# A CIN kernel on eight cores: layer 1 from four selected lists per block instead of a base list and shifted partner lists

### What does this kernel compute?

```python
# r_inputs: (512, 39, 16) f32; filters f0: (39*39, 128), f1 and f2: (128*39, 128)
x0 = xk = inputs
outs = []
for W in [f0, f1, f2]:
    b, f, d = x0.shape
    g = xk.shape[1]
    z = jnp.einsum('bfd,bgd->bfgd', x0, xk).reshape(b, f * g, d)
    cur = jnp.einsum('bpd,pm->bmd', z, W)
    outs.append(cur)
    xk = cur
y = jnp.sum(jnp.concatenate(outs, axis=1), axis=-1)
```

### Which lines change?

Each row of the 128 now names four fields (lists A, B, C, D), chosen so that the six products of two of its lists, over all rows, hold all 741 pairs. So a block has four selections in place of eight. ScalarE copies A, B and C of each block to SBUF, D stays in PSUM. VectorE makes the six product chunks from these. The squares of all 39 fields are a separate pass: VectorE squares the first 117 rows of list A, ScalarE rounds the head, VectorE writes the rest of 39 rows, and one fp32r pass of 117 rows closes each block. All four lists of block 0 are selected ahead of its chunks; those of block 1 stand between the last chunks of block 0. The loads of the layer-1 weights are six instead of four, `xcol` is loaded ahead of the last w1 groups, GpSimd casts three of the selection matrices before it symmetrises, ScalarE casts none, the head of x1 of block 1 is taken within tile 0, and `sum_d` of tile 0 stands one group later.

```diff
-FULL = 6
+LISTS = 4
+A, B_, C, D_ = range(LISTS)
+FACTORS = [(A, B_), (A, C), (A, D_), (B_, C), (B_, D_), (C, D_)]
+FULL = len(FACTORS)
 PT = FULL + 1
-RES = FULL
-RES_ROW = 32
-RES_TERMS = 3
-RES_PAIRS = F * (F + 1) // 2 - FULL * P
-RES_ROWS = (RES_TERMS - 1) * RES_ROW + RES_PAIRS
+SQ = FULL
+SQ_LOW_AT = 64
+SQ_ROWS = 117
 BW = N // 2
 NB = N // BW
 HEADS = 4
 HW = N // HEADS
 REST_ROW = 64
 ROWS_HL = REST_ROW + F
-SEL = (PT + 1) * P // 4
+SEL = LISTS * P // 4
 SEL_FIRST = 2
 AT_FIRST = SEL_FIRST * P // 4
-W0_PARTS = [(0, 1), (1, 2), (2, 4), (4, 7)]
+W0_PARTS = [(0, 1), (1, 2), (2, 3), (3, 4), (4, 5), (5, 7)]
...
-SHIFT_ORDER = [-1, 0, 1, 2, RES, 3, 4, 5]
-L1_ORDER = [0, 1, 2, 3, 4, RES, 5]
-SHIFTED = [(k, t) for k in range(NB) for t in SHIFT_ORDER]
-SHIFT_AT = {item: u for u, item in enumerate(SHIFTED)}
-AHEAD = 3
-TWO_SHIFTS = [(0, 0), (0, 5)]
-SEL_PARTS = [(-1, 0), (0, 1), (2, 4)]
-SEL_BY_DVE = (1, 2)
-SEL_BY_ACT = (4, PT)
-SYM_AFTER = [[], [0], [1, 2]]
-SPLIT = [(0, -1), (0, 0)]
+SELECTED = [(k, l) for k in range(NB) for l in range(LISTS)]
+SELECT_AT = {item: u for u, item in enumerate(SELECTED)}
+COPIED = {(0, A): 2, (0, C): 3, (0, B_): 5, (1, A): 6, (1, B_): 7, (1, C): 8}
+SEL_PARTS = [A, B_, D_]
 X_PARTS = [(0, AT_FIRST + BW), (AT_FIRST + BW, SEL + N)]
+X1H_AT = {(0, 6): 1}
 X1L_AT = {(1, 1): 1}
 Y1_AT = {(2, 1): 1}
-SUM_AT = {(j + 1, 6): j for j in range(TILES - 2)}
+SUM_AT = {(j + 1, 7 if j == 0 else 6): j for j in range(TILES - 2)}
...
+def rows_and_pairs():
+    rows = [[FIELD_NAMES.index(name) for name in row] for row in ROW_FIELDS.split()]
+    seen = set()
+    pairs = [[] for _ in range(PT)]
+    for r, fields in enumerate(rows):
+        for t, (a, b) in enumerate(FACTORS):
+            pair = frozenset((fields[a], fields[b]))
+            if pair not in seen:
+                seen.add(pair)
+                pairs[t].append((r, fields[a], fields[b]))
+        if r < SQ_ROWS:
+            pairs[SQ].append((r, fields[A], fields[A]))
+    return rows, pairs
...
-            for i in range(NG):
+            for i in range(6):
                 load_w1(sp, i)
             sp.dma_start(xcol[:, :], xcols[:, :]).then_inc(xcol_loaded, 16)
+            for i in range(6, NG):
+                load_w1(sp, i)
             sp.dma_start(xd[:, :], xdiag[:, :]).then_inc(xd_loaded, 16)
...
+            def select_halves(l):
+                pe.wait_ge(sel_ready, 2 * (SEL_PARTS.index(l) + 1))
+                for half in range(2):
+                    at = slice(half * HW, (half + 1) * HW)
+                    if l == A:
+                        pe.wait_ge(rest_ready, half + 1)
+                    pe.matmul(half_bank(l, half)[:, at], sel[:, l, :], xhl[:, at],
+                              start=True, stop=True).then_inc(list_full if half else half_full, 1)
+            def select(k, l):
+                if (k, l) == (0, C):
                     pe.wait_ge(sel_dve_ready, 2)
...
+                if (k, l) == (0, D_):
+                    pe.wait_ge(sel_ready, 2 * len(SEL_PARTS))
+                if (k, l) == (1, A):
+                    pe.wait_ge(late_rest_ready, 1)
+                if (k, l) == (1, C):
+                    pe.wait_ge(copied, COPIED[0, A])
+                if (k, l) == (1, D_):
+                    pe.wait_ge(copied, COPIED[0, B_])
+                pe.matmul(list_bank(k, l)[:, :], sel[:, l, :], xhl[:, cols_of(k)],
+                          start=True, stop=True).then_inc(list_full, 1)
             def layer1(k, t):
                 if k == 0 and t in [a for a, _ in W0_PARTS]:
                     pe.wait_ge(w0sym_ready, [a for a, _ in W0_PARTS].index(t) + 1)
...
                 pe.wait_ge(z_ready, k * FULL + t + 1)
-                mm = pe.matmul(l1out[k], w0sym[:, t, :], z[:, t, cols_of(k)],
-                               start=(t == L1_ORDER[0]), stop=(t == L1_ORDER[-1]))
-                if t == L1_ORDER[-1]:
-                    mm.then_inc(l1_done, 1)
+                pe.matmul(l1out[k], w0sym[:, t, :], z[:, t, cols_of(k)], start=(t == 0), stop=False)
+            def squares(k):
+                if k == 0:
+                    pe.wait_ge(w0sq_ready, 2)
+                pe.wait_ge(sq_rest_ready, k + 1)
+                pe.matmul(l1out[k], w0sq[:, :], zsq[:, cols_of(k)], start=False, stop=True).then_inc(l1_done, 1)
...
-            for item in SHIFTED[:AHEAD]:
-                shift(*item)
+            select_halves(A)
+            select_halves(B_)
+            select(0, C)
+            select(0, D_)
             keep_warm(vbank[2], WARM_GAP)
...
+            layer1(0, 0)
+            layer1(0, 1)
+            layer1(0, 2)
+            select(1, A)
+            layer1(0, 3)
+            select(1, B_)
+            layer1(0, 4)
+            select(1, C)
+            layer1(0, 5)
+            select(1, D_)
+            layer1(1, 0)
+            layer1(1, 1)
+            layer1(1, 2)
+            squares(0)
+            layer1(1, 3)
+            layer1(1, 4)
+            layer1(1, 5)
+            squares(1)
...
-            def copy_half_base(half):
+            def copy_half(l, half):
                 at = slice(half * HW, (half + 1) * HW)
...
+                if l == B_:
+                    act.wait_ge(z_ready, 1)
+                elif half:
+                    act.wait_ge(list_full, 1)
+                else:
+                    act.wait_ge(half_full, 1)
+                act.activation(lists[:, l, at], half_bank(l, half)[:, at], ACT.Copy).then_inc(copied, 1)
+            def copy_list(k, l):
+                act.wait_ge(list_full, SELECT_AT[k, l] + 1)
+                act.activation(lists[:, l, cols_of(k)], list_bank(k, l)[:, :], ACT.Copy).then_inc(copied, 1)
+            def head_sq(k):
+                act.wait_ge(sq_ready, k + 1)
+                act.activation(zsq[:, cols_of(k)], sq[:, cols_of(k)], ACT.Copy).then_inc(sq_head_ready, 1)
...
-            act.activation(sel_out(0, *SEL_BY_ACT), sel_in(*SEL_BY_ACT), ACT.Copy).then_inc(sel_act_ready, 1)
-            copy_half_base(0)
-            copy_half_base(1)
-            act.activation(sel_out(REST_ROW, *SEL_BY_ACT), sel_in(*SEL_BY_ACT), ACT.Copy).then_inc(sel_act_ready, 1)
-            act.wait_ge(x_loaded[1], 16)
             head_x(2)
+            copy_half(A, 0)
+            copy_half(A, 1)
+            copy_list(0, C)
             head_x(3)
-            head_res(0)
+            copy_half(B_, 0)
+            copy_half(B_, 1)
+            copy_list(1, A)
+            copy_list(1, B_)
             head_w1(0)
+            copy_list(1, C)
             head_w1(1)
+            head_sq(0)
             head_w1(2)
-            copy_base(1)
-            for i in range(3, 6):
+            head_sq(1)
+            head_w1(3)
+            head_x1(0)
+            for i in range(4, NG):
                 head_w1(i)
-            head_x1(0)
-            head_res(1)
-            for i in range(6, NG):
-                head_w1(i)
-            head_x1(1)
             act.wait_ge(xcol_loaded, 16)
             for j, i in STEPS:
                 if KINDS[j][i] != "v":
                     scale(j, i)
+                if (j, i) in X1H_AT:
+                    head_x1(X1H_AT[j, i])
...
             def half_product(half):
                 at = slice(half * HW, (half + 1) * HW)
-                dve.wait_ge(base_ready, half + 1)
+                dve.wait_ge(copied, half + 1)
                 if half:
-                    dve.wait_ge(shift_full, SHIFT_AT[0, 0] + 1)
+                    dve.wait_ge(list_full, SELECT_AT[0, B_] + 1)
                 else:
                     dve.wait_ge(half_full, 2)
-                op = dve.tensor_tensor(z[:, 0, at], split_bank(0, half)[:, at], base[:, at], ALU.mult)
+                op = dve.tensor_tensor(z[:, 0, at], half_bank(B_, half)[:, at], lists[:, A, at], ALU.mult)
                 if half:
                     op.then_inc(z_ready, 1)
...
+            def product(k, t):
+                a, b = FACTORS[t]
+                if b == D_:
+                    dve.wait_ge(list_full, SELECT_AT[k, D_] + 1)
+                    other = list_bank(k, D_)[:, :]
+                else:
+                    dve.wait_ge(copied, max(COPIED[k, a], COPIED[k, b]))
+                    other = lists[:, b, cols_of(k)]
+                if (k, t) == (0, 4):
+                    dve.wait_ge(copied, COPIED[0, B_])
+                dve.tensor_tensor(z[:, t, cols_of(k)], other, lists[:, a, cols_of(k)], ALU.mult).then_inc(z_ready, 1)
+            def square(k):
+                a = lists[0:SQ_ROWS, A, cols_of(k)]
+                dve.tensor_tensor(sq[:, cols_of(k)], a, a, ALU.mult).then_inc(sq_ready, 1)
+            def rest_sq(k):
+                dve.wait_ge(sq_head_ready, k + 1)
+                out = zsq[0:F, cols_of(k)]
+                dve.tensor_tensor(out, sq[0:F, cols_of(k)], out.bitcast(F32), ALU.subtract).then_inc(sq_rest_ready, 1)
...
-            products(0, 1)
-            products(0, 2)
-            res_product(0)
-            products(0, 3)
```

(193 more changed lines are left out.)

### What did one profiled run look like?

How to read it: one execution, slowest core, us unless ns; L and a number is a source line. 1 busy time by engine, 2 the same in 40 slices (tenths; PEclk the granted TensorE clock), 3 DMA queues, 4 the chain that set the end, 5 groups by cost and what they waited for, 6 DMA issues and landing times.

```text
span 88.1 us, 1663 instructions; the slowest of 8 cores (87.4 to 88.1 us)
## 1 busy us (share of the span) xinstructions
PE 83.9 (95%) x501; PEld 64.1 (73%) x501; DVE 68.4 (78%) x219; ACT 52.9 (60%) x164; POOL 65.0 (74%) x75
## 2 busy tenths in 40 slices
PE   5999998999999999999999999999999999999980
PEld 5965454443888887887887888788788788878660
DVE  4395784789388997998998698699599878899521
ACT  3583259790886597378287569747828748921310
POOL 1187789999978798769778968867985886897000
DMA  1898999999996100000000000000000000000010
GB/s 24 189 198 239 275 312 305 323 354 317 338 333 264 42 0 0 0 0 15 4 0 0 7 0 0 0 0 4 0 0 0 0 0 0 0 4 7 0 30 7
DMA packets 3521, 7.91 MB, mean 90 GB/s; under 512 B 682, under 2 KB 1258, under 8 KB 3384
## 3 DMA queue, kind: packets, MB, share of 16 engines
q1 hardware_dynamic: 3460, 7.69, 29.0%
q10 hardware_dynamic: 52, 0.11, 0.4%
HBM read 7.70 MB, written 0.10 MB: 89 GB/s over the span
## 4 chain that ended last, share of the span: by engine, by line
PE 79%; DMA 10%; SPq 4%; DVE 2%; ACT 2%; issue 1%; DVEq 0%
DMA w1raw<-w 10%; PE vbank L363 9%; PE vbank L364 9%; PE vbank L365 9%; PE sbank L361 8%; PE sbank L360 8%; PE sbank L359 8%; PE Sbank L333 6%; PE Sbank L381 3%; PE vbank L361 3%; PE vbank L360 3%; PE vbank L359 3%; PE l1bank L400 3%; PE vbank L400 2%; SPq L269 2%; PE l1bank L381 1%
## 5 line engine op out<-in xcount | busy, mean ns | idle before, releaser
L618 DVE SCALAR_TENSOR_TENSOR acc<-vbank,xcol,acc 128x128 f32<-128x128 f32 x168 | 46.1, 342 | 6.4 <-PE vbank L365 5.9
L487 ACT ACTIVATE prod<-sbank,xcol 128x128 f32<-128x128 f32 x128 | 36.3, 370 | 16.7 <-PE sbank L361 16.5
L691 POOL TENSOR_TENSOR prod<-prod,prod 128x512 f32<-128x512 f32 x24 | 31.0, 1291 | 4.2 <-ACT prod L487 1.5
L363 PE MATMUL vbank<-w1h,x1l 128*128 128x512 f32 (+1 forms) x37 | 15.6, 421 | 0.0
L364 PE MATMUL vbank<-w1h,x1h 128*128 128x512 f32 (+1 forms) x37 | 14.1, 380 | 0.0
L365 PE MATMUL vbank<-w1l,x1h 128*128 128x512 f32 (+1 forms) x37 | 14.1, 380 | 0.0
L681 POOL TENSOR_TENSOR w1l<-w1raw,w1h 128x512 fp32r<-128x512 f32 (+1 forms) x10 | 12.2, 1258 | 0.1
L359 PE MATMUL sbank<-w1h,x1h 128*128 128x512 f32 x29 | 11.6, 400 | 0.0
L361 PE MATMUL sbank<-w1h,x1l 128*128 128x512 f32 x29 | 11.4, 393 | 0.0
L360 PE MATMUL sbank<-w1l,x1h 128*128 128x512 f32 x29 | 11.4, 392 | 0.0
L704 POOL TENSOR_TENSOR prod<-prod,acc 128x256 f32<-128x256 f32 x7 | 5.1, 735 | 4.9 <-DVE acc L618 4.9
(11 more groups left out here) (90 smaller groups left out, 114.9 us busy)
## 6 DMA issues: line engine op xcount, KB each, us to landing
w1raw<-w SPq DMA_DIRECT2D x9, 256.0 KB, 8.4
w2raw<-w SPq DMA_DIRECT2D x4, 512.0 KB, 14.1
xd<-xdiag SPq DMA_DIRECT2D x1, 1280.0 KB, 11.7
w2raw<-w SPq DMA_DIRECT2D x1, 448.0 KB, 16.0
w0pair<-w SPq DMA_DIRECT2D x1, 384.0 KB, 7.8
w0pair<-w SPq DMA_DIRECT2D x2, 128.0 KB, 3.7
w0pair<-w SPq DMA_DIRECT2D x1, 256.0 KB, 5.6
w1raw<-w SPq DMA_DIRECT2D x1, 192.0 KB, 8.7
```

The costliest lines, as they stand in the source:

```text
L363: pe.matmul(out, l, wh, start=True, stop=False)
L487: op = act.activation(out[:, e * M:(e + 1) * M], sbank[k % RING][:, e * M:(e + 1) * M], ACT.Copy, scale=xcol[:, j * F + f + e:j * F + f + ...
L618: op = dve.scalar_tensor_tensor(a, src, x, a, ALU.mult, ALU.add)
L691: pool.tensor_tensor(p[:, :], o[:, :], p[:, :], ALU.add).then_inc(adds_done[j], 1)
```

### How long did it take before?

| | |
|---|---|
| time, median of 3 runs | 89.47 us (89.43 to 91.05) |
| span of the profiled execution (its own time is not given separately), slowest core | 88.1 us |
| spans of the 8 cores | 87.4 to 88.1 us, granted TensorE clock 0.997 to 1.000 |
| TensorE busy | 83.9 us (95%) |
| VectorE busy | 68.4 us (78%) |
| GpSimd busy | 65.0 us (74%) |
| ScalarE busy | 52.9 us (60%) |
| chain that ended last | TensorE 79%, DMA 10%, SyncE's queue 4% |

### What happened to the run time?

Change in run time: +1.6%.

The changed kernel takes 91.09 us (median of 4 runs, 90.96 to 99.69) against 89.55 us for the kernel before (89.43 to 91.05): the ratio is 1.0162, 95% interval 1.0128 to 1.0196. So it is 1.5 us slower, where 3.0 us less was forecast. In the execution of 99.69 us cores 2 and 3 had a granted clock of 0.834, and the ratio leaves it out.

A forecast was written before the change was run, and what follows sets the result against it. TensorE was taken to bound layer 1, VectorE nearly tying: 11.7 us of work would start scores at 18.7 instead of 21.99 us, gaining about 3.2 us, less 0.2 us for small waits, giving 86.5 us, range 85.5 to 88.4.

The forecast's parts named there:

- the price of a pass: VectorE in layer 1: each pass costs 0.69 us, assumed also for operands all in SBUF.
- forecast to tie with TensorE: VectorE in layer 1: passes from about 6.1 us end near 18.0 us, nearly tying with TensorE's scores at 18.7 us.
- The forecast's own sum: VectorE in layer 1: twelve products, two squares, two rests at 0.69 us, from about 6.1 us to near 18.0 us.
- The count of passes: VectorE in layer 1: as many passes as before, namely twelve products, two squares and two rests.
- TensorE's work: Layer 1 behind the first chunk: chunks 10.3, selections 0.9, squares 0.5 us; 11.7 us if nothing waits, scores at 18.7 us.
- GpSimd's term: w1l made in 12.16 us from about 12.5 us; tenth group ready at 24.7 us, wanted about 24.9 us; no long wait.
- The rival named: ScalarE's copies and w1 heads late, VectorE then GpSimd behind, tiles lose the gain: 90.5 us; slower by over 2%: 0.03.
- the forecast gain: Start of the tiles: about 3.2 us gained, less 0.2 us for small waits, giving 86.5 us.
- its baseline: Layer 1 before the change: TensorE from 6.98 us to the first score pass at 21.99 us, 15.0 us.

### Why was the prediction wrong?

**The main cause.** The changed kernel copies lists A, B and C to SBUF, so that VectorE's passes on them have two SBUF inputs, and runs them while GpSimd subtracts w1's rounded heads from SBUF. The two engines shut each other out for whole instructions. A VectorE pass of 0.68 us took 1.75 to 1.77 us, a GpSimd subtraction of 1.26 us took 1.72 to 2.32 us. Reading the second factor from its PSUM bank instead, and keeping the squares in PSUM, with the same operations in the same order, brought all passes of block 1 back to 0.67 to 0.69 us and the kernel from 92.07 to 89.55 us on one chip, below the kernel before (91.2 us). Keeping both SBUF inputs and letting GpSimd write zeros to w1's rests, so that it read nothing there, did the same for the passes (0.68 us, one run). The cause is shown from both sides.

**The step that failed first: the price of a pass.** The prediction counted VectorE's sixteen passes of layer 1 at 0.69 us each, "which I also assume for operands all in SBUF". That price came from a row with one operand in PSUM. On a core at full clock seven passes with two SBUF inputs ran over it: the second product of block 0 took 0.79 us, the fourth 1.68 us, its square 0.84, the first product of block 1 0.81, the square of block 1 1.77, its second product 1.75 and the rest of 39 rows 1.16 us. Above 0.69 that is 0.10 + 0.99 + 0.15 + 0.12 + 1.08 + 1.06 + 0.47 = 4.0 us, in an engine that was forecast to tie with TensorE. About 1.4 us of it was covered by an error the other way: passes that follow without a wait start 0.60 us apart and not 0.69, so 16 of them need 1.4 us less. (The forecast's own sum does not come out either: sixteen passes of 0.69 us from 6.1 us end at 17.1, not at 18.0, and no term is named for the rest.) VectorE's layer 1 ended at 20.4 us instead of 18.0, and the first scores, forecast for 18.7 us, started at 21.77; before, the same core started them at 21.38.

**The count of passes was right and TensorE's work was about 1 us short, but neither decided.** The prediction gave TensorE 11.7 us of layer-1 work from its first chunk to the scores. It took 14.94 us (6.83 to 21.77): it waited 1.85 us for the second product of block 1 and 0.25 us for weights from GpSimd, and each of the four chunks with which it starts or goes on behind a stop shows 1.12 to 1.14 us in the chain of waits instead of 0.86, about 1.05 us together. In the version that reads from PSUM the scores started at 19.3 to 20.4 us on two chips, at least 0.8 us ahead of the kernel before, whose traced cores start them at 21.27 to 21.99.

**GpSimd's term failed in the second place.** Its ten w1 rests were forecast at 12.16 us from about 12.5 us, with "no long wait" behind them. They took from 12.81 to 27.55 us, 14.74 us, as four of them took turns with VectorE. The score passes still had them in time, so that far the forecast held, but tile 0's sum came 0.23 us late. With the late start (0.39 us) this makes 0.62 us, which the cores at full clock carry to the end: on the same core 88.1 us of span against 87.4.

**The clock was not in the sum.** TensorE was never idle for long in the kernel before (busy 7.63 of 8 us from 14 to 22 us). Now it waits 1.8 us, and on cores 0 and 7 of the profiled execution the granted clock falls to 0.50 (1.2 GHz) behind the wait; two other executions each have one such core, at 89.2 and 89.4 us of span. That puts the first scores of such a core at 23.14 instead of 21.77 us and its end at 89.3 instead of 88.1, and the time is that of the slowest core. 28 small matmuls in the gap removed the fall to 0.50: the slowest core of the traced executions ended at 89.2 instead of 90.2 us on the chip where both ran, and the time fell from 92.07 to 91.02 us. So of the 1.5 us of the result about 0.6 us is what all cores lose, and what is left, about 0.9 us, is put down to the clock on the slowest core, by difference; both go back to the same passes, since it is they that TensorE waits for.

**The rival named was close in kind.** It had VectorE and GpSimd fall behind and the kernel end at 90.5 us, but through late copies of ScalarE. ScalarE's copy held VectorE only for 0.43 us in block 1. The chance given to any slowdown over 2% was 0.03; the measured 1.6% fell within 2%, a case given 0.19, and 91.09 us lies outside the range of 85.5 to 88.4 us.

**Would 86.5 us have come without the exclusion?** Not on these chips. The version that reads from PSUM gained 1.7 us on each of two chips (ratio 0.9802, 0.9755 to 0.9849, on one), not 3.0. Its TensorE is busy without a gap, and its cores had a granted clock of 0.81 from about 14 to 30 us; on a die where the kernel before kept 1.00 in 7 of 7 executions, it had a mean of 0.967 in 4 of 4. From the first scores to tile 0's sum it took 13.6 to 13.7 us there against 12.2 us in the changed kernel at full clock, so about 1.4 us of the lead went back. Part of the forecast gain was in its baseline, too: the start of 21.99 us is that of one core, and the other seven of the kernel before start their scores at 21.38 to 21.56 us. "TensorE: Matmul & The Clock Gate" of the Trainium skill, section "Seeing it yourself", describes a peak-current limit that takes a whole die to 13/16 of the clock and holds it while the load lasts. The traces agree in the level, 0.81, and in that all four cores of a die show it here. They differ in two things, and there the measurement decides: the stretch ended at about 30 us with TensorE busy throughout behind it (0.99 to 1.00 from 30 to 78 us), and in other executions two cores of a die had the lower clock beside two at 1.00 (cores 2 and 3 at 0.834, cores 0 and 1 at 1.000, in the changed kernel's execution of 99.69 us). What brings it on stays open. The missing wait alone does not: the kernel before, busy 6.00 of 6 us from 14 to 20 us on a traced core, kept 1.00.

### What carries over to other kernels?

Before an operand is moved from PSUM to SBUF, look at what GpSimd does in that stretch: a VectorE pass with two SBUF inputs and a GpSimd operation that reads SBUF take turns (1.7 us for a pair here, 0.68 us for the pass alone), and a price read from a row with a PSUM operand doesn't hold. If the bank is still live, copy the list for one factor and read the other from PSUM. Where a change opens a wait of TensorE, count its clock behind the wait as well. Where a faster version shows a lower granted clock than the one before, don't count the whole of the time won.

### What was not expected of the hardware?

- The exclusion costs both sides: up to 1.1 us for VectorE in a pass of 0.68 us, 0.46 to 1.06 us for GpSimd in one of 1.26 us. Its order varies: mostly the engines alternate, but once VectorE had two passes in a row while GpSimd waited.
- Behind a wait of 1.8 us in TensorE the granted clock fell to 0.50 on cores 0 and 7, and stayed at 1.00 on cores 1 to 6, with about the same busy time (0.48 to 0.78 of 2 us).
- Chips differ for the same kernel: the kernel before took 89.55, 91.34 and 91.2 us on three, by clock alone as far as the cores' lists show (die 1 at 1.00 and 87.5 us, die 0 at 0.97 and 89.1 us, in one execution).
